# Six tables looked up in block 2 instead of four, 113 gathers instead of 115, and a last fetch that holds one group alone

### What does this kernel compute?

```python
e = jnp.stack([tbl_0[ids[:, 0]], ..., tbl_31[ids[:, 31]]], axis=1)  # 512 x 32 x 256
iu, ju = jnp.triu_indices(32, k=1)
z = jnp.einsum('bnd,bmd->bnm', e, e)[:, iu, ju]
h = jnp.concatenate([z, dense_ctx], axis=1)
h = jnp.maximum(h @ W_top1 + b_top1, 0.0)   # 512 x 512
h = jnp.maximum(h @ W_top2 + b_top2, 0.0)   # 512 x 256
y = h @ W_top3                              # 256 x 1
```

### What does the change do?

Block 2 looks up six tables instead of four. It needs 26 fetches instead of 28, so that there are 116 fetches (58 pairs instead of 59), 113 of them gathers, and 12 units instead of 10. Units with 8 steps in a pair appear, and all units still lie in pairs 1 to 38. Two more tables (1 MB each) are loaded behind pairs 15 to 19. The last fetch is now the last group's alone; the 8 rows of it that would serve other groups are fetched as single rows by SyncE and transposed ahead of it. The last group's dots are made by `gram_to_z` column by column in the layout of `z` and go there in one copy. The MLP stages move by some pairs, and ScalarE issues its loads and moves behind its copies of a pair instead of ahead of them.

```diff
--- before.py
+++ after.py
@@ -30,11 +30,12 @@
-HOTS = (0, 4, 4, 2)
+HOTS = (0, 4, 6, 2)
 HOT = max(HOTS)
 HOT_CHUNKS = 8
 HOT_BATCH = BATCH - BLOCK
-UNIT = tuple((l, b) for b in range(BLOCKS - 1) for l in range(HOT - HOTS[b + 1], HOT))
+UNIT = tuple((l, b) for b in range(BLOCKS - 1)
+             for l in reversed(range(HOT - HOTS[b + 1], HOT)))
 UNITS = len(UNIT)
 UNIT_STEPS = HOT_CHUNKS * CHUNKS
 MASKS = 3
@@ -49,10 +50,15 @@
 PAIRS = FETCHES // 2
 RING = 24
+FIRST_SHARED = tuple(BLOCK_GROUPS * (b + 1) - HOTS[b] - (b == BLOCKS - 1) for b in range(BLOCKS))
+EXTRA_ROWS = P - OWN[-1]
 PARTS = tuple((BLOCK_GROUPS * b + first, BLOCK_GROUPS * b + end) for b in range(BLOCKS)
               for first, end in (((0, 16), (16, 32)) if b < BLOCKS - 2 else
                                  ((0, 16), (16, 24), (24, 32)) if b < BLOCKS - 1 else
-                                 ((0, 8), (8, 16), (16, 24), (24, 32))))
+                                 ((0, 8), (8, 16), (16, 24), (24, 31))))
 SET = 32
@@ -83,8 +89,8 @@
 FIRST_IDLE_PASSES = (26, 36)
-SET_AT = {52: 0, 55: 1}
-SUM_AT = {56: 0}
+SET_AT = {51: 0, 54: 1}
+SUM_AT = {55: 0}
 def block_of(fetch):
@@ -92,6 +98,8 @@
 def group_of(fetch):
+    if fetch == FETCHES - 1:
+        return GROUPS - 1
     b = block_of(fetch)
     return BLOCK_GROUPS * b + fetch - FIRST_FETCH[b]
@@ -126,30 +134,30 @@
 DOTS_AT = dots_by_pair()
-MOVE_AT = {**{21 + n: ((0, n),) for n in range(MOVES)}, **{35 + n: ((1, n),) for n in range(MOVES)},
-           46: ((2, 0), (2, 1)), 47: ((2, 2), (2, 3))}
+MOVE_AT = {**{20 + n: ((0, n),) for n in range(MOVES)}, **{34 + n: ((1, n),) for n in range(MOVES)},
+           44: ((2, 0), (2, 1)), 45: ((2, 2), (2, 3))}
 def mlp_stages():
     at = {}
     for n in range(2 * N1):
-        at.setdefault(26 + n, []).append(("h1", 0, n // 2, n % 2, 2))
+        at.setdefault(29 + n, []).append(("h1", 0, n // 2, n % 2, 2))
     for m in range(N2):
-        at.setdefault(35 + m, []).append(("h2", 0, m))
-    at.setdefault(38, []).append(("y", 0))
+        at.setdefault(38 + m, []).append(("h2", 0, m))
     for n in range(N1):
-        at.setdefault(40 + n, []).append(("h1", 1, n // 2, n % 2, 2))
+        at.setdefault(39 + n, []).append(("h1", 1, n // 2, n % 2, 2))
+    at.setdefault(40, []).insert(0, ("y", 0))
     for m in range(2, N1):
-        at.setdefault(42 + m, []).append(("h1", 1, m, 0, 1))
+        at.setdefault(41 + m, []).append(("h1", 1, m, 0, 1))
     for m in range(N2):
-        at.setdefault(47, []).append(("h2", 1, m))
-    at.setdefault(48, []).append(("y", 1))
+        at.setdefault(46, []).append(("h2", 1, m))
+    at.setdefault(47, []).append(("y", 1))
     for m in range(N1):
-        at.setdefault(48 + m, []).append(("h1", 2, m, 0, 1))
+        at.setdefault(47 + m, []).append(("h1", 2, m, 0, 1))
     for m in range(N2):
-        at.setdefault(53, []).append(("h2", 2, m))
-    at.setdefault(54, []).append(("y", 2))
+        at.setdefault(52, []).append(("h2", 2, m))
+    at.setdefault(53, []).append(("y", 2))
     return at
@@ -162,7 +170,7 @@
     pair = 1
     for unit in range(UNITS):
         first = 0
-        for steps in (5, 5, 6) if unit in (0, 1, 2, 7) else (3, 3, 3, 3, 4) if unit > 7 else (4, 4, 4, 4):
+        for steps in (8, 8) if unit in (5, 7) else (5, 5, 6) if unit < 10 else (3, 3, 3, 3, 4):
             at[pair] = (unit, first, first + steps)
             first += steps
             pair += 1
@@ -175,8 +183,9 @@
 FIRST_USE = {l: min(n for n, (table, _) in enumerate(UNIT) if table == l) for l, _ in UNIT}
 UNIT_START = {unit: pair for pair, (unit, first, _) in LOOKUP_AT.items() if first == 0}
-LOAD_AT = {1: ("table", 1, 0), 2: ("table", 1, 1), 4: ("table", 2, 0), 5: ("table", 2, 1), 6: ("ids", 1),
-           7: ("table", 3, 0), 8: ("table", 3, 1), 9: ("ids", 2),
+LOAD_AT = {1: ("table", 4, 0), 2: ("table", 4, 1), 4: ("table", 3, 0), 5: ("table", 3, 1), 6: ("ids", 1),
+           7: ("table", 2, 0), 8: ("table", 2, 1), 9: ("ids", 2),
+           15: ("table", 1, 0), 17: ("table", 1, 1), 18: ("table", 0, 0), 19: ("table", 0, 1),
            **{10 + n: ("w1_packed", n) for n in range(PACKED)}, 16: ("w2",),
            **{24 + n: ("w1", n) for n in range(SLOTS)}}
@@ -196,9 +205,9 @@
         idx = sb("idx", [P, FETCHES], I32)
         ident = sb("ident", [P, P])
         rows = sb("rows", [P, RING, DIM])
-        single_sb = sb("single_sb", [1, 2, SP_ROWS + ACT_ROWS], I32)
-        row_at = sb("row_at", [1, SP_ROWS + ACT_ROWS], I32)
-        single_rows = sb("single_rows", [P, len(SINGLE), DIM])
+        single_sb = sb("single_sb", [1, 2, SP_ROWS + ACT_ROWS + EXTRA_ROWS], I32)
+        row_at = sb("row_at", [1, SP_ROWS + ACT_ROWS + EXTRA_ROWS], I32)
+        single_rows = sb("single_rows", [P, len(SINGLE) + 1, DIM])
         hot_ids_sb = sb("hot_ids_sb", [P, BLOCKS - 1, HOT, BLOCK], I32)
         hot_number_i = sb("hot_number_i", [P, HOT_CHUNKS], I32)
         hot_number = sb("hot_number", [P, HOT_CHUNKS])
@@ -238,7 +247,8 @@
         hot_bank = hot_ps[:].rearrange("p a b -> p (a b)")
         last_ps = [xt_ps[:, PAIRS % 2, 0, 0, :], hot_ps[:, 0, :]]
-        last_shared_ps = [xt_ps[:, PAIRS % 2, 0:1, 0:1, OWN[-1]:P], hot_ps[:, 0:1, OWN[-1]:P].unsqueeze(1)]
+        last_dots = xt_ps[:, (PAIRS - 1) % 2, 0, 0, 0:SLOTS * QUADS].rearrange("p (s q) -> p s q", q=QUADS)
         last_banks = [gram_ps[:, n].rearrange("p a b -> p (a b)")[:, 0:H1 // 2]
                       for n in ((len(PARTS) - 2) % 3, (len(PARTS) - 3) % 3)]
@@ -265,11 +275,13 @@
         looked_up = sem("looked_up")
         hot_copied = sem("hot_copied")
         rows_landed = [sem(f"rows_landed_{n}") for n in range(RING)]
-        single_landed = [sem(f"single_landed_{n}") for n in range(len(SINGLE))]
+        single_landed = [sem(f"single_landed_{n}") for n in range(len(SINGLE) + 1)]
         transposed = sem("transposed")
         xt_ready = sem("xt_ready")
         xt_last_dve = sem("xt_last_dve")
         xt_last_act = sem("xt_last_act")
+        last_gram_done = sem("last_gram_done")
+        z_last = sem("z_last")
         hot_placed = sem("hot_placed")
         hot_placed_last = sem("hot_placed_last")
         gram_done = sem("gram_done")
@@ -331,15 +343,22 @@
             s = QUADS * group_of(2 * pair) - BLOCK
             b = block_of(2 * pair)
+            if pair == PAIRS - 1:
+                for l in range(2):
+                    s = QUADS * group_of(2 * pair + l) - BLOCK
+                    last = copy(xt[:, pair % 2, :, l, :, COLD[b]:FIELDS],
+                                hot_xt[:, :, s:s + QUADS, HOT - HOTS[b]:HOT])
+                return last
             return copy(xt[:, pair % 2].rearrange("p k l q f -> p k (l q) f")[:, :, :, COLD[b]:FIELDS],
                         hot_xt[:, :, s:s + 2 * QUADS, HOT - HOTS[b]:HOT])
         def place_hot_last(copy, b):
-            s = BLOCK * b - QUADS * HOTS[b]
+            s = QUADS * FIRST_SHARED[b] - BLOCK
             return copy(last_xt[:, b - 1, :, 0:HOTS[b]].rearrange("p k g q f -> p k (g q) f")[:, :, :, COLD[b]:FIELDS],
                         hot_xt[:, :, s:s + QUADS * HOTS[b], HOT - HOTS[b]:HOT])
         def fetch_rows(engine, kind, lo, hi):
             _, starts = nc.values_load_multi_w_load_instructions(
                 row_at[:, lo:hi], engines=[kind], min_val=0, max_val=(tables.shape[0] - 1) * ROW_BYTES,
@@ -359,6 +378,8 @@
             for lo in range(0, SP_ROWS, LOAD):
                 for _ in fetch_rows(sp, mybir.EngineType.SP, lo, min(lo + LOAD, SP_ROWS)):
                     pass
+            for _ in fetch_rows(sp, mybir.EngineType.SP, P * len(SINGLE), P * len(SINGLE) + EXTRA_ROWS):
+                pass
             sp.wait_ge(y_copied, BLOCKS)
             sp.dma_start(y.rearrange("b o -> o b"), y_row[:]).then_inc(y_stored, 16)
             sp.wait_ge(y_stored, 16)
@@ -422,7 +443,23 @@
             def gram_last(b):
                 pe.wait_ge(hot_placed_last, b)
                 for n in range(HOTS[b]):
-                    gram_group(BLOCK_GROUPS * (b + 1) - HOTS[b] + n, last_xt[:, b - 1, :, n])
+                    gram_group(FIRST_SHARED[b] + n, last_xt[:, b - 1, :, n])
+            def gram_to_z():
+                pe.wait_ge(dense_loaded, 16)
+                nc.tensor.matmul(last_dots[0:FIELDS, 0, :], ident[0:FIELDS, 0:FIELDS],
+                                 z[0:FIELDS, 0, BATCH - QUADS:BATCH])
+                for q in range(QUADS):
+                    for k in range(CHUNKS):
+                        x = xt[:, (PAIRS - 1) % 2, k, 1, q, :]
+                        for jq in range(QUADS):
+                            lo = 1 if jq == 0 else 0
+                            last = nc.tensor.matmul(last_dots[FIELDS * jq:FIELDS * (jq + 1), lo:SLOTS, q],
+                                                    x, x[:, SLOTS * jq + lo:SLOTS * (jq + 1)],
+                                                    start=(k == 0), stop=(k == CHUNKS - 1))
+                last.then_inc(last_gram_done, 1)
```

(44 more changed lines are left out.)

### Where does the old version spend its time?

The page is one execution under the profiler, slowest core; times in us unless marked ns, Lnnn a source line. Parts: engine busy times, 40 slices in busy tenths (PEclk is TensorE's granted clock), DMA queues, the critical chain, the costliest instruction groups (busy, mean ns, idle before and its releaser), DMA issues.

```text
span 242.1 us, 7532 instructions
## 1 busy us (share of the span) xinstructions
PE 175.4 (72%) x2978; PEld 146.2 (60%) x2978; DVE 94.4 (39%) x299; ACT 52.5 (22%) x163; POOL 110.6 (46%) x122
## 2 busy tenths in 40 slices
PE   7821104977877677586958859869878599999985
PEld 7710003966766566575848749758656487777754
DVE  2600001214443526272452522741454626746742
ACT  0000000110132011413022320341033324534551
POOL 5777772556645565454553552555655613000000
PEclk9975555799999999799797997988979959999999
DMA  3763331476746525323153543233323302000000
GB/s 85 247 226 101 109 109 58 150 245 183 225 140 173 171 84 160 89 79 90 56 174 93 171 152 99 78 90 86 86 67 90 85 26 78 6 3 3 3 3 0
DMA packets 11218, 25.25 MB, mean 104 GB/s; under 512 B 2926, under 2 KB 4430, under 8 KB 11184
## 3 DMA queue, kind: packets, MB, share of 16 engines
q0 software_dynamic: 5520, 15.08, 20.9%
q10 hardware_dynamic: 4876, 9.25, 12.5%
q1 hardware_dynamic: 788, 0.45, 0.7%
HBM read 24.55 MB, written 0.00 MB: 101 GB/s over the span
## 4 chain that ended last, share of the span: by engine, by line
PE 49%; issue 19%; another core or an unknown queue 15%; ACTq 7%; ACT 4%; DMA 3%; DVE 2%; POOL 1%
PE gram_ps L415 12%; PE hot_ps L451 12%; PE xt_ps L400 8%; PE act_ps L481 4%; ACTq L349 3%; PE dve_ps L481 3%; ACTq L753 2%; ACT z L301 2%; PE hot_ps L459 2%; PE dve_ps L526 2%; PE hot_ps L497 1%; PE act_ps L526 1%; DMA rows<-tables,idx 1%; ACT z L308 1%
## 5 line engine op out<-in xcount | busy, mean ns | idle before, releaser
L382 POOL DMA_INDIRECT rows<-tables,idx x115 | 109.9, 955 | 90.7 <-PE xt_ps L400 48.1
L415 PE MATMUL gram_ps<-xt 128*32 128x32 f32 x1888 | 47.3, 206 | 45.2 <-issue 43.7
L415 PEld LDWEIGHTS gram_ps<-xt 128*32 128x32 f32 x1888 | 33.9, 114 | 62.7 <-issue 60.5
L451 PE MATMUL hot_ps<-mask,hot_sb 128*128 128x128 f32 x320 | 51.6, 311 | 9.4 <-ACT hot_xt L788 5.3
L451 PEld LDWEIGHTS hot_ps<-mask,hot_sb 128*128 128x128 f32 x320 | 44.0, 214 | 11.4 <-issue 10.1
L400 PE MATMUL xt_ps<-ident,rows 128*128 128x128 f32 x228 | 38.2, 288 | 2.4 <-issue 1.3
L317 DVE COPY xt<-xt_ps 128x512 f32<-128x512 f32 x16 | 11.1, 692 | 62.0 <-remote 33.2
L328 DVE COPY last_xt<-xt_ps 128x64 f32<-128x64 f32 (+3 forms) x44 | 10.8, 246 | 59.9 <-PE xt_ps L400 45.2
L400 PEld LDWEIGHTS xt_ps<-ident,rows 128*128 128x128 f32 x228 | 28.4, 149 | 6.1 <-issue 4.3
L334 ACT COPY xt<-hot_xt 128x64 f32<-128x64 f32 (+1 forms) x43 | 10.2, 236 | 95.8 <-remote 63.0
L320 DVE COPY xt<-xt_ps 128x448 f32<-128x448 f32 (+2 forms) x43 | 26.7, 620 | 0.0
(11 more groups left out here) (53 smaller groups left out, 93.2 us busy)
## 6 DMA issues: line engine op xcount, KB each, us to landing
single_rows<-tables SPq DMA_DIRECT2D x320, 1.0 KB
hot_sb<-hot_tables ACTq DMA_DIRECT2D x8, 512.0 KB
w_sb<-w ACTq DMA_DIRECT2D x8, 256.0 KB
rows<-tables,idx POOLq DMA_INDIRECT x115
w_packed_sb<-w_packed ACTq DMA_DIRECT2D x5, 256.0 KB
single_rows<-tables ACTq DMA_DIRECT2D x64, 1.0 KB
hot_ids_sb<-hot_ids ACTq DMA_DIRECT2D x3, 256.0 KB
w_sb<-w ACTq DMA_DIRECT2D x1, 512.0 KB
```

The costliest lines, as they stand in the source:

```text
L382: pool.indirect_dma_start(rows[:, n % RING, :], None, tables, bass.IndirectOffsetOnAxis(idx[:, fetch:fetch + 1], 0)).then_inc(rows_landed[ ...
L415: last = nc.tensor.matmul(gram_ps[FIELDS * q:FIELDS * (q + 1), part % 3, at, :], x, x, start=(k == 0), stop=(k == CHUNKS - 1))
L451: last = nc.tensor.matmul(hot_ps[:, k, :], hot_sb[:, l, c, P * k:P * (k + 1)], mask[:, unit % MASKS, c, :], start=(c == 0), stop=(c == HOT ...
```

### How long did it take before?

| | |
|---|---|
| measured, median | 241.72 us |
| the profiled execution's own time | 243.92 us |
| its span | 242.1 us, mean granted TensorE clock 0.88 |
| TensorE busy with matmuls (PE) | 175.4 us, 72% |
| TensorE weight loads (PEld) | 146.2 us, 60% |
| VectorE (DVE) | 94.4 us, 39% |
| ScalarE (ACT) | 52.5 us, 22% |
| GpSimd (POOL) | 110.6 us, 46% |
| DMA | 25.25 MB, 104 GB/s on average |

### What did the forecast say?

The prediction took TensorE's stream as the bound: 241.7 + 8.0 (lookup steps) - 0.6 (transposes) - 1.5 (idle time) - 0.4 (end) = 247.2 us. It predicted 247 us, range 240.5 to 252.

### Did it help?

The kernel now needs 3.5% more time.

| | before | changed |
|---|---|---|
| time, median of 10 runs each | 241.79 us | 250.72 us |
| ratio | | 1.0354, 95% interval 1.0303 to 1.0405 |
| span of the profiled execution | 242.1 us | 249.7 us |
| mean granted TensorE clock in it | 0.88 | 0.90 |

What follows compares the result with a forecast made beforehand.

Steps and rivals of the forecast that it cites:

- 32 steps are 8.0 us: TensorE, pairs 1 to 38: two lookups more, of 16 steps each at 0.25 us a step, add 8.0 us.
- Two gathers fewer buy only the transposes, 0.6 us: TensorE's stream: two gathers fewer save only one pair's four transposes, about 0.6 us.
- the gathers are ahead: GpSimd's gathers run ahead of TensorE: 90.7 us idle before them, 48.1 us of it for a transpose freeing a slot.
- Idle time put down to issue is not a wait; 1.5 us of it may swallow lookups: Before the dots' matmuls on TensorE: 45.2 us idle, put down to issue, could swallow part of the lookups; 1.5 us off.
- At the end 0.4 us goes: End of the kernel: the last group's matmuls leave the line and run beside ScalarE's copies, saving perhaps 0.4 us.
- The two extra loads come well before their use: Loads of the two added tables (2 MB): they come well before their use; no time was added for them.
- The other side, 238 us, by lookups that cost nothing and a pair given back: Whole kernel: lookups cost nothing, the saved pair gives some 3.5 us back, about 238 us; faster by over 1% 0.20.

### Why the forecast's side was right and its reasons were not

The time, 250.7 us, lies in the range of 240.5 to 252 and on the side forecast. The loss is 8.9 us where 5.5 were summed, and most terms of the sum were something else, so that the side and the near size are in good part luck.

**Main cause.** (A pair is two fetches of table rows, the step in which TensorE's stream goes on. A unit is one lookup of a table from SBUF for a block of 128 samples, 16 steps on TensorE.) The loss has two parts.

First, stalls of TensorE at the start of two lookup units. The changed kernel loses 2.6 us at pair 17 and 6.3 us at pair 22 of the traces, is 5.4 us behind at pair 43 since the kernel before has stalls of its own, and gets 3.35 us back for the saved pair. Both jumps are where a unit with 8 steps in a pair starts directly behind another unit: TensorE waits 1.8 and 3.3 us for ScalarE's copy of the unit before, and with the 8 steps behind it this is longer than the gathers of that pair hide. The second jump meets a pair with only one gather (the other fetch comes as single rows), so that next to nothing was hidden. With 6 of the 8 steps left out of each of these stretches the two pairs were 4.4 us shorter and the waits as long as before; so steps and waits have about equal shares. Of the steps' share, some 1.5 us at pair 17 is the clock: the same 8 steps took 3.3 us at a granted clock of 0.50 and 1.9 us at 1.00. In the waits ScalarE issues DMAs ahead of its copy (before the second, a move of dots for 1.04 us and two single rows for 0.68 us); with one load of 0.37 us less in front of it the first wait was 1.43 us instead of 1.83. When only the end and the copies of dots were mended, 4.9 us of the loss stayed (244.89 us beside 240.04 us), with both stalls in the trace; some 1.0 us of that trace is the price of the earlier copies.

Second, 3.5 us (ratio 1.0354 down to 1.0208, with intervals that don't overlap) went with the last fetch of before and block 2's copies one pair earlier: at the start of block 3 the copies of two parts of dots fell into one pair, 12 in a row on VectorE and on ScalarE (3.3 us), which held up the next fetches' copies, the moves and an activation, and the last group's separate products added 0.8 us at the end.

**"32 steps are 8.0 us": the step that failed.** It took TensorE's stream as the bound and priced a lookup step at 0.25 us everywhere. In the traces a pair takes 3.4 us with 3, 4, 5 or 6 steps alike. Leaving 24 steps out of the two added tables' lookups, in pairs of 5 and 6 steps, took the time to 247.43 us beside 241.41, 3.3 us less than the changed kernel, or 0.14 us a step. Leaving as many out of the two units of 8 steps gave 249.87 us beside 241.53, with a lower clock. Two units of the kernel before drawn together into pairs of 8 steps with empty pairs behind cost nothing (240.02 beside 240.04 us). By the traces, steps cost where they stick out of what the gathers hide.

**"Two gathers fewer buy only the transposes, 0.6 us".** Wrong, and for the reason that made the step price wrong. GpSimd waits for TensorE to free a slot, which was read as "the gathers are ahead". But the kernel before with six gathers left out took 234.38 us beside 240.04 us, and pairs with one gather 1.8 to 2.6 us instead of 3.3 to 3.8. The saved pair gave 3.35 us in the trace. The rows of wait name the last releaser; they don't say that the other side is free of cost.

**"Idle time put down to issue is not a wait; 1.5 us of it may swallow lookups".** It was 45.2 us, but 23.7 us of that lie in the dots of pair 0, where no lookup step is. The other 21.5 us lie almost all in the pairs in which gathers are issued: from the end of the gathers on, pairs of 2.1 us show no such gaps. Up to 6 steps a pair disappear there, where the forecast took 1.5 us.

**"At the end 0.4 us goes".** It came out as a loss of 0.8 us. That the last group's matmuls leave the line of the copies was right, but they were put ahead of the third set's product on TensorE, which then set the end.

**"The two extra loads come well before their use".** They cost nothing that shows: without their 2 MB the ratio stayed, 1.0357 beside 1.0354.

**The other side, 238 us, by lookups that cost nothing and a pair given back.** Half of its mechanism was real: in most pairs up to six steps were free, and the pair gave 3.35 us. What it left out are the waits for ScalarE at each unit's start (9.6 us instead of 5.3) and the pile of copies.

**The clock.** It does not explain the loss as a whole: from 45 us to the start of block 3 the mean granted clock was 0.93 before and 0.95 in the changed kernel. But it moves single stalls, as at pair 17, and leaving TensorE work out lowered it: with 24 steps less in the two units of 8 steps the mean clock was 0.85 to 0.88, beside 0.88 to 0.91. So such a run understates what the work cost. The Trainium skill ("TensorE: Matmul & The Clock Gate", Part 1) has the idle state as the slow one, and the traces agree: the clock fell at 93.1 and 113.6 us, in waits of TensorE that began at 91.7 and 111.2 us. Not each such wait is followed by a fall: with block 2's copies one pair earlier the same wait of 1.83 us left the clock at 1.00.

**What stays open.** The traces have the units and the saved pair at 2.0 us net at the start of block 3, while 4.9 us stayed in the times; what makes up the difference is not known beyond the 1.0 us named above. The shares of steps and waits are read from traces; each run that took steps away changed the clock too. Where the 3.3 us of the run with fewer steps in the added tables' lookups come from is not known, as its traced execution was a long one that doesn't show them. The moved MLP stages and ScalarE's new order (copies first, then moves and loads) were not tried by themselves. Nor is it known how GpSimd's gathers hold up TensorE. The traces show that it happens (dots' matmuls that stop for 0.5 us and more, as gathers are issued), not why.

### What carries over to other kernels?

Before pricing work on the engine that looks busiest, lay the starts of one copy per stage side by side: an even pace that ignores how much work a stage holds means that something else sets it, and then mainly the stages that leave the pace cost time. When a schedule loses a stage, check which pieces of other engines fall into the same stage. Where an engine waits for a copy, look at what the copying engine issues ahead of it. Judge a run that leaves TensorE work out only with its granted clock beside it, and prefer runs that move the same work.

### What did the runs show of the hardware?

- With two gathers issued in it a pair takes 3.4 us, with up to 6 lookup steps in it (TensorE was busy for 2.8 us of such a pair, 57.35 to 60.68 us in the changed kernel); with one it takes 1.8 to 3.1 us, by what TensorE has to do. A gather is busy for 0.95 us on GpSimd, with 0.3 us before the next.
- At the start TensorE stands in pair 0's dots from 13.6 to 40.3 us, with single matmuls 0.7 to 2.8 us apart, while GpSimd issues gathers each 1.25 us until 36 us; no run here tests this.
- The same 8 lookup steps took 1.9 us at a granted clock of 1.00 and 3.3 us at 0.50.
- Taking 24 lookup steps out of 192 lowered the mean granted clock from 0.88 to 0.91 down to 0.85 to 0.88 where they came from the two units of 8 steps; where they came from the next two units it was 0.87 to 0.90.
